# Mamba block of a decoder layer: order of the in-projection's last block and of the first scan steps

### What does this kernel compute?

```python
zxbcdt = jnp.einsum('bld,ed->ble', u, in_proj_w)
z, xBC, dt = jnp.split(zxbcdt, [D_INNER, D_INNER + CONV_DIM], axis=-1)
conv = causal_depthwise_conv(xBC, conv_w)                 # 4 taps
xBC = jax.nn.silu(conv + conv_b)
x, Bm, Cm = jnp.split(xBC, [D_INNER, D_INNER + NGROUPS * D_STATE], axis=-1)
dt = jax.nn.softplus(dt + dt_bias)
dA = jnp.exp(dt * -jnp.exp(A_log))
def step(h, inputs):
    dA_t, dt_t, B_t, x_t, C_t = inputs
    h = h * dA_t[:, :, None, None] + jnp.einsum('bh,bn,bhp->bhpn', dt_t, B_t, x_t)
    return (h, jnp.einsum('bhpn,bn->bhp', h, C_t))
y = ys + D[None, None, :, None] * x
y = rmsnorm(y * jax.nn.silu(z), ssm_norm_w)
return jnp.einsum('ble,de->bld', y, out_proj_w)
```

### Which lines change?

The dt product becomes the first fill of a block (it was the fifth), and its transposes and the addition of the bias follow the third fill. In the last block the softplus runs after the first convolution pair instead of after the second; the edge products and step 0's decay product are issued before the last z product; and VectorE's last pair is split by step 0's mask, which is issued after the first two of its six accumulating taps. The last block's SiLUs of the third pair move behind the exponential of step 1's decay, and the third pair's transposes and copies into step 1. The scan's small buffers are laid out anew so that these overlaps are allowed, two banks are exchanged, a second computation of `neg_a` is dropped, and the start of the scan waits for less. Helper functions that only move up are left out below.

```diff
--- before.py
+++ after.py
@@ -239,12 +239,14 @@
         conv = carve(work, at, CONV_TILES, BLOCK)
         at = [2 * INNER]
         decay = carve(work, at, SSM_HEADS, P)
+        at = [4 * (TAPS - 1 + BLOCK)]
+        xw = carve(work, at, SSM_HEADS, HEAD_DIM)
+        gated_junk = carve(work, at, INNER)
+        at = [CONV_TILES * (TAPS - 1 + BLOCK)]
         xdt = carve(work, at, SSM_HEADS, HEAD_DIM)
-        xw = carve(work, at, SSM_HEADS, HEAD_DIM)
         xd = carve(work, at, SSM_HEADS, HEAD_DIM)
-        gated_junk = carve(work, at, INNER)
+        cb_step = carve(work, at, BATCH, 2, P)
         gated = carve(work, at, INNER)
-        cb_step = carve(work, at, BATCH, 2, P)
         state = carve(work, at, BATCH, SSM_HEADS, HEAD_DIM)
 
         at = [CONV_TILES * (TAPS - 1 + 2 * BLOCK)]
@@ -394,7 +396,7 @@
 
 
         TILE_B, TILE_C = 0, 1
-        FILLS = [("conv", 0), ("conv", 1), ("conv", 2), ("conv", 3), ("dt", 0), ("conv", 4), ("conv", 5), ("z", 0), ("z", 1),
+        FILLS = [("dt", 0), ("conv", 0), ("conv", 1), ("conv", 2), ("conv", 3), ("conv", 4), ("conv", 5), ("z", 0), ("z", 1),
                  ("z", 2), ("z", 3)]
         FILL_BANKS = (2, 3, 7)
         WIN_SPLITS = [slice(2 * INNER, IN_PROJ), slice(INNER, 2 * INNER), slice(0, INNER)]
@@ -584,14 +586,12 @@
 
             pool.wait_ge(log_decay_ready, 1)
 
-            pool.wait_ge(w_filled, len(FILLS) * BLOCKS)
-            pool.wait_ge(dt_filled, BLOCKS)
+            pool.wait_ge(w_filled, len(FILLS) * (BLOCKS - 1))
             spread_decay(0, step_of(0, 0)[1])
-            pool.wait_ge(halo_done, (CONV_TILES // 2) * BLOCKS + 1)
-            pool.wait_ge(t_filled, 6 * BLOCKS)
-            pool.wait_ge(t_drained, 5 * BLOCKS)
+            pool.wait_ge(t_filled, 6 * BLOCKS - 2)
             skip_input(0, step_of(0, 0)[1])
             spread_decay(1, step_of(0, 1)[1])
+            pool.wait_ge(halo_done, (CONV_TILES // 2) * BLOCKS + 1)
             pool.wait_ge(edges_ready, 1)
             for c in steps(pool, 0, CHUNKS, last=1):
                 for b in range(BATCH):
@@ -601,6 +601,8 @@
                         spread_decay(n + 2, step_of(c + 1, b)[1])
                     if holds(n, 0, TILES - 1):
                         skip_input(n + 1, step_after(c, b)[1])
+                    if isinstance(n, int) and n == 1:
+                        pool.wait_ge(t_drained, 5 * BLOCKS)
 
             first = slice(0, BLOCK_TILES)
             pool.wait_ge(gated_squared, step_of(BLOCK_TILES - 1, 0)[0] + 1)
@@ -761,27 +763,28 @@
                 if f == 1 and i == TILES // 2 // BLOCK_TILES:
                     act_e.wait_ge(values_ready, BATCH)
                 act_e.wait_ge(t_filled, 6 * i + fill + 1)
+                source = bank(7 if i == BLOCKS - 1 and f == 3 else 4 + fill % 2)
                 to = cb[:, tiles, 1, :] if f == 0 else xtok[:, tiles, (f - 1) * P:f * P]
-                nc.scalar.copy(to, bank(4 + fill % 2).rearrange("p (t s) -> p t s", s=P)).then_inc(t_drained, 1)
+                nc.scalar.copy(to, source.rearrange("p (t s) -> p t s", s=P)).then_inc(t_drained, 1)
 
             split_x_high(0)
             square_x(1)
             for i in range(BLOCKS):
                 if i:
-                    drain(i, 0), silu(i - 1, 4), silu(i - 1, 5), drain(i, 1), drain(i, 2), drain(i, 3)
+                    drain(i, 0), drain(i, 1), silu(i - 1, 4), silu(i - 1, 5), drain(i, 2), drain(i, 3)
                     drain_tokens(i - 1, 3), drain_tokens(i - 1, 4)
                 else:
                     drain(i, 0), drain(i, 1), drain(i, 2), drain(i, 3)
                     split_win_high(2)
-                    nc.scalar.activation(neg_a[:, :], vec[:, VEC["a_log"]], ACT.Exp).then_inc(neg_a_exp, 1)
-                drain(i, 4), silu(i, TILE_B), silu(i, TILE_C), drain(i, 5), drain(i, 6), drain_tokens(i, 0)
+                drain(i, 4)
+                if i == BLOCKS - 1:
+                    act_e.wait_ge(dt_abs, 1)
+                    nc.scalar.activation(sp_u, sp_u, ACT.Exp, scale=-1.0).then_inc(dt_exp, 1)
+                silu(i, TILE_B), silu(i, TILE_C), drain(i, 5), drain(i, 6), drain_tokens(i, 0)
                 if i == 0:
                     square_x(2), square_x(3)
                 if i + 1 < BLOCKS:
                     split_x_high(i + 1)
-                else:
-                    act_e.wait_ge(dt_abs, 1)
-                    nc.scalar.activation(sp_u, sp_u, ACT.Exp, scale=-1.0).then_inc(dt_exp, 1)
                 silu(i, 2), silu(i, 3)
                 if i == 2:
                     act_e.wait_ge(wout_low_ready, INNER // P)
@@ -792,7 +795,6 @@
                         nc.scalar.activation(wout_high[:, k, :], wout[:, k, :], ACT.Copy,
                                              scale=vec[:, VEC["ssm_w"]][:, k:k + 1]).then_inc(wout_high_ready, 1)
                 drain(i, 9), drain_tokens(i, 2), drain(i, 10)
-            silu(BLOCKS - 1, 4), silu(BLOCKS - 1, 5), drain_tokens(BLOCKS - 1, 3), drain_tokens(BLOCKS - 1, 4)
 
 
             def split_gated_high(n):
@@ -830,11 +832,10 @@
 
 
             act_e.wait_ge(edges_filled, 1)
-            nc.scalar.activation(edges, bank(2, 3 * TILES * SSM_HEADS).rearrange("p (a t h) -> p a t h", a=3, t=TILES),
+            nc.scalar.activation(edges, bank(6, 3 * TILES * SSM_HEADS).rearrange("p (a t h) -> p a t h", a=3, t=TILES),
                                  ACT.Exp).then_inc(edges_ready, 1)
 
-            act_e.wait_ge(halo_done, (CONV_TILES // 2) * BLOCKS + 1)
-            act_e.wait_ge(t_filled, 6 * BLOCKS)
+            act_e.wait_ge(t_filled, 6 * BLOCKS - 2)
             copy_cb(0, step_of(0, 0)[1], 0)
             exp_decay(0)
             for c in steps(act_e, 0, CHUNKS, last=1):
@@ -843,16 +844,22 @@
                     before, before_tile = step_of(c, 0) if b else step_of(c - 1, 1)
                     if holds(n, 1):
                         split_gated_high(before)
-                        if holds(before, 0, STATE_STEPS):
+                        if holds(before, 1, STATE_STEPS):
                             copy_state(before, 1 - b)
                     if holds(n, 0, TILES - 1):
                         copy_cb(n + 1, step_after(c, b)[1], 1 - b)
+                    if isinstance(n, int) and n == 1:
+                        drain_tokens(BLOCKS - 1, 3), drain_tokens(BLOCKS - 1, 4)
+                        copy_state(before, 1 - b)
                     if holds(n, 1):
                         square_gated(before, before_tile)
                     if holds(n, 2):
                         drain_mixed(n - 2, step_of(c - 1, b)[1])
                     if holds(n, 0, TILES - 1):
                         exp_decay(n + 1)
+                    if isinstance(n, int) and n == 0:
+                        silu(BLOCKS - 1, 4), silu(BLOCKS - 1, 5)
+                        act_e.wait_ge(halo_done, (CONV_TILES // 2) * BLOCKS + 1)
 
             def square_hs(i):
 
@@ -1086,7 +1093,7 @@
                 nc.vector.tensor_tensor(log_parts[:, :, 1, :], log_decay, log_parts[:, :, 0, :], ALU.subtract) \
                     .then_inc(log_decay_ready, 1)
 
-            def convolve(i, m):
+            def convolve(i, m, between=None):
 
                 done = TAPS * (CONV_TILES * i + m)
                 need(dve, t_filled, 6 * (i - 1) + m + 2)
@@ -1098,6 +1105,8 @@
                                             conv_w[:, place, TAPS - 1:TAPS], conv_b[:, place:place + 1],
                                             ALU.mult, ALU.add).then_inc(taps_done, 1)
                 for k in range(TAPS - 1):
+                    if between and k == 1:
+                        between()
                     for u in range(2):
                         dve.wait_ge(taps_done, done + 2 * k + u + 1)
                         nc.vector.scalar_tensor_tensor(
@@ -1111,13 +1120,60 @@
 
                 split_low(hT_ready, hT_split, x_parts[:, i % 2, 0], x_parts[:, i % 2, 1], i)
 
...
             split_x_low(0)
             for i in range(BLOCKS):
                 tiles = slice(BLOCK_TILES * i, BLOCK_TILES * (i + 1))
-                convolve(i, TILE_B)
-                if i == 0:
-                    split_win_low(2)
-                convolve(i, 2)
                 dve.wait_ge(dt_filled, i + 1)
                 dt_rows = bank(6).rearrange("p (t s) -> p t s", s=P)[:, :, DT_ROWS]
                 nc.vector.tensor_tensor(dt[:, tiles, :], dt_rows, per_row(vec[:, VEC["dt_bias"]], BLOCK_TILES), ALU.add) \
@@ -1127,14 +1183,18 @@
                     v = dt[:, :, :].rearrange("p t h -> p (t h)")
                     nc.vector.scalar_tensor_tensor(sp_u, v, -1.0, v, ALU.mult, ALU.max).then_inc(dt_abs, 1)
 
+                convolve(i, TILE_B)
+                if i == 0:
+                    split_win_low(2)
+                if i == BLOCKS - 1:
+                    softplus()
+                convolve(i, 2)
                 dve.wait_ge(t_filled, 6 * i + 2)
```

(150 more changed lines are left out.)

### Where does the old version spend its time?

The page is one execution under the profiler, slowest core; times in us unless marked ns, Lnnn a source line. Parts: engine busy times, 40 slices in busy tenths (PEclk is TensorE's granted clock), DMA queues, the critical chain, the costliest instruction groups (busy, mean ns, idle before and its releaser), DMA issues.

```text
span 585.4 us, 9212 instructions
## 1 busy us (share of the span) xinstructions
PE 521.9 (89%) x3190; PEld 442.2 (76%) x3190; DVE 363.5 (62%) x655; ACT 268.5 (46%) x529; POOL 207.8 (35%) x195
## 2 busy tenths in 40 slices
PE   4879998499999976969999979699999989999995
PEld 3768886377887864858777877589999778988974
DVE  3798989558778768542645445437777554475433
ACT  4767767445455446521523224536566334233230
POOL 2251000467777716462725331300000024244151
PEclk9989999789999986997999999759999989999998
DMA  8600000000000033000000000000000000010111
GB/s 299 166 5 1 1 1 0 2 1 2 0 0 0 0 120 132 0 2 0 1 0 1 1 0 2 1 1 1 0 0 0 0 1 1 1 37 2 36 37 36
DMA packets 11880, 13.01 MB, mean 22 GB/s; under 512 B 5450, under 2 KB 10058, under 8 KB 11594
## 3 DMA queue, kind: packets, MB, share of 16 engines
q1 hardware_dynamic: 11850, 12.62, 6.7%
HBM read 10.35 MB, written 2.26 MB: 22 GB/s over the span
## 4 chain that ended last, share of the span: by engine, by line
PE 78%; DVE 8%; ACT 6%; issue 4%; POOL 2%; DMA 1%; SPq 0%; POOLq 0%; ACTq 0%; DVEq 0%
PE psum L1435 42%; PE psum L1621 11%; PE psum L1753 7%; PE psum L1585 5%; PE psum L1738 4%; DVE work L1103 2%; PE psum L1765 2%; PE psum L1596 2%; PE psum L1665 1%; PE psum L1474 1%; PE psum L1550 1%; POOL act_low L631 1%; DMA wide<-in_wv 1%; ACT square_junk_late L864 1%; PE psum L1776 1%
## 5 line engine op out<-in xcount | busy, mean ns | idle before, releaser
L631 POOL TENSOR_TENSOR act_low<-mlp_work,act_high 128x512 fp32r<-128x512 f32 (+1 forms) x48 | 66.7, 1394 | 106.5 <-ACT act_high L904 106.1
L1301 DVE TENSOR_TENSOR mlp_work<-mlp_work,psum 128x512 f32<-128x512 f32 x44 | 30.0, 686 | 66.3 <-PE psum L1435 52.7
L1621 PE MATMUL psum<-down_high,act_high 128*128 128x256 f32 x192 | 58.7, 306 | 7.5 <-DVE mlp_work L1270 5.2
L904 ACT CAST act_high<-mlp_work 128x512 fp32r<-128x512 f32 (+1 forms) x48 | 29.7, 620 | 63.9 <-PE psum L1621 57.7
L1621 PE MATMUL psum<-down_low,act_high 128*128 128x256 f32 x192 | 56.0, 292 | 0.0
L1621 PE MATMUL psum<-down_high,act_low 128*128 128x256 f32 x192 | 55.1, 287 | 0.0
L1103 DVE SCALAR_TENSOR_TENSOR work<-work,vec 128x512 f32<-128x512 f32 x72 | 52.1, 795 | 0.0
L896 ACT ACTIVATE mlp_work<-psum 128x512 f32<-128x512 f32 (+1 forms) x48 | 28.4, 597 | 49.5 <-PE psum L1435 49.3
L1621 PEld LDWEIGHTS psum<-down_high,act_high 128*128 128x128 f32 x192 | 37.5, 196 | 13.0 <-DVE mlp_work L1270 5.7
L1753 PEld LDWEIGHTS psum<-values,att_work 128*128 128x128 f32 (+1 forms) x320 | 41.1, 209 | 0.5 <-ACT att_work L974 0.5
L1753 PE MATMUL psum<-values,att_work 128*128 128x51 f32 (+2 forms) x320 | 41.3, 290 | 0.0
(11 more groups left out here) (190 smaller groups left out, 1329.7 us busy)
## 6 DMA issues: line engine op xcount, KB each, us to landing
stream<-in_x SPq DMA_DIRECT2D x4, 512.0 KB, 8.2
late<-in_ffn_gu SPq DMA_DIRECT2D x1, 1536.0 KB, 8.8
out<-mlp_work SPq DMA_DIRECT2D x3, 512.0 KB, 2.9
mlp_gu<-in_mlp_gu SPq DMA_DIRECT2D x1, 1408.0 KB, 11.0
wide<-in_win SPq DMA_DIRECT2D x2, 512.0 KB, 6.6
late<-in_mlp_down SPq DMA_DIRECT2D x1, 768.0 KB, 4.2
late<-in_ffn_down SPq DMA_DIRECT2D x1, 768.0 KB, 10.2
wide<-in_wout SPq DMA_DIRECT2D x1, 512.0 KB, 8.9
```

The source lines that it names most:

```text
L631: nc.gpsimd.tensor_tensor(act_low[0:rows, m, :], act[0:rows, m % 2, :], act_high[0:rows, m, :].bitcast(f32), ALU.subtract).then_inc(p.act_ ...
L904: nc.scalar.copy(act_high[0:rows, m, :], act[0:rows, m % 2, :]).then_inc(p.act_high_ready, 1)
L1301: nc.vector.tensor_tensor(act[:, m % 2, :], silu_gate[:, m % 2, :], bank(3 + 2 * (m % 2)), ALU.mult) \
L1621: last = nc.tensor.matmul(out, lhsT, rhs, start=ms[0] == 0 and k == 0, stop=ms[-1] == PAIRS - 1 and k == len(triples) - 1)
```

### How fast was the old version?

| | |
|---|---|
| time, median of 3 runs | 584.11 us (581.07 to 584.7) |
| profiled execution, its own time | 587.52 us |
| its span in the profile | 585.4 us |
| mean granted TensorE clock | 0.942 |
| PE / DVE / ACT / POOL busy over the span | 89% / 62% / 46% / 35% |
| stretch 75 to 100 us: PE, DVE, ACT, POOL busy | 22.46, 22.26, 17.93, 0.00 us; clock 1.00 |
| stretch 100 to 125 us | 16.29, 14.64, 11.12, 11.53 us; clock 0.80 |
| stretch 125 to 150 us | 25.00, 19.05, 12.37, 18.91 us; clock 1.00 |

### Faster or slower?

The edit cost 1.3% of the run time.

| | before | after |
|---|---|---|
| time, median | 584.4 us (4 runs, 581.07 to 585.67) | 590.67 us (4 runs, 590.61 to 594.41) |
| ratio, 95% interval | | 1.0134 (1.0079 to 1.0189) |
| span of the profiled execution, its clock | 585.4 us, 0.942 | 588.6 us, 0.951 |
| first, second, third intra-chunk product of the scan | 116.39, 123.14, 129.65 us | 120.97, 128.83, 137.62 us |
| last product of the scan ends | 217.00 us | 223.56 us |

What follows compares the result with a forecast made beforehand. VectorE bounds the last in-projection block, then a serial handover and a TensorE chain of 6.24 us per scan step. Later first product, steps 0 and 1 and late pairs sum to +3 to +4 us; less slack, 586.5 us, range 581.5 to 591.5.

Steps and rivals of the forecast that it cites:

- steps 0 and 1: First two scan steps: added convolution taps, SiLUs, transposes, copies, table loads and ScalarE's queue delaying step 2's exponential cost 1.5 to 2 us.
- VectorE's list did not become shorter, and what stands before the mask became longer: Last block's handover: second pair ends near 105 us, not 95.4; some 13 us of serial work follow before the first intra product.
- The late first pairs: In-projection blocks: dt first delays the last block's first pair from 85.65 to near 87.1 us; earlier blocks add up to 1 us.
- the start of the first intra product: Start of the scan: first intra-chunk product near 118 us, 1 to 2 us later than before.
- The discount: End of the sum: a little taken off +3 to +4 us for overlooked slack, giving 586.5 us.
- The strongest case for the other side: Handover: decay product and exponential finish during VectorE's third pair, hiding the mask; first step near 112 us, time 580 us.

### Why the direction was right and the size too small

**The main cause.** The kernel became slower by 6.3 us (ratio 1.0134) because the way from the last block's start to the third scan step grew by 6.19 us, from 49.41 to 55.60, and because the blocks ahead of it, with dt filled first, took 1.10 us longer; at the scan's end its trace is 6.56 us late. No single edit made it; the runs split the 6.19 us in two. With dt filled first alone, the kernel took 587.48 us (ratio 1.0078) and the way was 52.42 us, 3.01 us of the 6.19. With the early softplus as well and the old handover it was 51.98 us. The new handover, the first mask inside the third pair and that pair's SiLUs and transposes in steps 0 and 1, brought it to 55.60 us, 3.62 us more. This is shown for the stretch up to the scan. The kernels' times follow it only roughly: with the softplus alone put back behind the second pair, the third step started 5.89 us later than before and the ratio was still 1.0027, as the stretch behind the scan took 358.9 us there, at a granted clock of 0.97, against 368.4 us in before and 365.0 us in after. How much of the 6.3 us arises behind the scan is open.

**VectorE's list did not become shorter, and what stands before the mask became longer: right.** The change was read as taking transposes and a convolution pair out of the handover but leaving the mask behind a serial chain that starts at the second pair's end. In the trace after, that pair ends at 107.16 us (forecast: near 105), and the chain from there to the first intra product takes 13.81 us (forecast: some 13). What the forecast did not see is that two waits face each other: TensorE stands 7.53 us for the second pair, then VectorE stands 5.09 us for TensorE. In the kernel before, the softplus and the third pair ran while TensorE made the z products. When the z products alone were issued earlier, into TensorE's wait, the way to the first product shrank by 2.75 us, from 38.95 to 36.20; when the softplus alone was put back behind the second pair, by 2.77 us. Either restores the overlap. With the old handover the same early softplus cost nothing, 37.61 us to the first product against 37.64 without it. So ahead of the first product the early softplus and the split third pair harm only together.

**The late first pairs: nearly right.** The forecast had the last block's first pair at 87.1 us, 1.45 us late, and allowed up to 1 us more for the earlier blocks; the pair began at 88.90, with the last block's start 1.78 us late. Inside the last block its taps start 7.79 us behind that start instead of 5.87, 1.92 us more. The product of 1.40 us and the four transposes of 0.43 us that the forecast put there make 1.83; it had counted little more than the product. Of the 1.78 us, 1.10 are the change: from the first block's transposes to the same ones of the third it takes 39.50 us in the kernel before and 40.60 to 40.66 us in all seven kernels with dt first. TensorE waits there for a SiLU, 0.28 us and then 0.55 us in after, where it had no such wait before. The other 0.68 us were there at the first block already, where the seven kernels lie between 39.14 and 42.09 us and before at 40.74, so it is not shown to be the change. One collision belongs to all seven: GpSimd's normalization (L524 in after) took 3.23 us and the halo copy of VectorE beside it 1.74 us. The same two took 1.91 and 0.23 us before, when they only just met. The first of the two waits of TensorE was over before that halo copy; whether the second comes from it is not shown.

**The first step of the sum that failed: the start of the first intra product, forecast near 118 us, 1 to 2 us late, and measured at 120.97, 4.58 us late.** 1.78 us of it is the late block start, and from there the way is 2.80 us longer. Against the forecast the second pair came 0.38 us late beyond the block's lateness, and the chain behind it took 0.8 us more than 13. TensorE's lower clock is in that chain and the forecast did not name it: after the wait of 7.53 us the two z products took 4.30 us where two products at full clock, those of the block before, take 2.77, so 1.53 us more. The same holds one term on, and there the forecast put it at nothing. The first intra product itself took 3.64 us against 2.58, and the step to the second grew by 1.11 us. In all seven kernels with dt first, with the old handover and the new, that product took 3.64 to 3.68 us and the step 7.85 to 8.05 instead of 6.75. The granted clock between 116 and 130 us was 0.88 before and 0.63 after, a mix of the 1.2 and the 2.4 GHz level. The stretch by engines (length, busy us of PE, PEld, DVE, ACT and POOL, granted clock, DMA share, GB/s), of the kernel before:

```profile
116.00:130.00 14.00, 12.74 (x72) 10.33 (x72) 7.70 (x11) 4.34 (x8) 9.36 (x10) 0.88 0.00 1
```

and of the kernel after:

```profile
116.00:130.00 14.00, 8.94 (x37) 7.23 (x37) 9.47 (x12) 7.25 (x11) 5.53 (x6) 0.63 0.01 2
```

PE is busy for 8.94 us instead of 12.74 and yet its products are longer. The kernel before had a stretch at 0.50 too, from 108 to 114 us behind an idle time of 5.48 us, but from 122 us on it had 1.00; after had 0.50 from 106 to 110 us and again from 120 to 128 us. The Trainium skill, TensorE: Matmul & The Clock Gate, section "What's actually happening", has the clock set by how busy the array has been recently, with 1.2 GHz as the idle level and 2.4 GHz as the busy one; the trace agrees, with 0.50 granted behind TensorE's idle times of 7.53 and 5.15 us.

**The step that failed most, steps 0 and 1: the size too small, and the wrong link named.** The forecast was 1.5 to 2 us, with ScalarE's table loads and queue holding back step 2's exponential. Measured are 3.39 us: 1.11 of lower clock, as above, and 2.28 between the second and the third product. With both table loads taken out of these steps that last gap went from 8.79 to 8.62 us only: the loads hide in waits. With the square of step 0's tile also put ahead of the two token copies in ScalarE's order it went to 7.88. So 0.74 us of it was the order of ScalarE's queue, but toward VectorE and not toward the exponential: step 1's gate multiplication overwrites the tile that the square reads, it waited 1.26 us for it in after (1.47 with the loads taken out), and then ran into GpSimd's select and took 1.91 us instead of 0.69. Of the other 1.37 us over before, 0.88 are the eight transposes on TensorE; the rest is mostly a short idle time ahead of the inter-chunk product, put down here to the state copy that stands behind the token copies, which no run tested.

**The discount was the wrong way.** The terms as stated, 1 to 2, 1.5 to 2 and up to 1 us, add up to between 2.5 and 5; the forecast called the sum 3 to 4 us and then took "a little" off for overlooked slack, to 586.5 us, 2.4 over the 584.11 us known for the kernel before. Nothing in the rows stood behind the cut; what was overlooked were costs. With the terms as measured, 1.78 + 2.80 + 1.11 + 2.28, the third product is 7.97 us late. Part of that came back in the scan's last step (the scan ends 6.56 us late): its transposes and its last projection took 1.11 and 2.37 us at the lower clock in before, 0.66 and 1.39 in after.

**The strongest case for the other side did not come.** It had the mask hidden in the third pair and the first step at 112 us. VectorE reached the mask with four taps still to do, but waited for the exponential: the mask began at 119.49 us.

### What carries over to other kernels?

Work moved earlier on one engine helps only if the other engines' program orders still overlap it. Before moving a link ahead, list for each engine what stands before it in its own queue, and look for two engines that then wait for each other in turn; here z products that had run beside other work became 4.3 us of the path, and moving them off it gave 2.75 us back. When work is put between steps of a closed chain, ask which buffer each displaced instruction releases: two small copies ahead of the wrong instruction cost 0.74 us, two table loads 0.17. And a new idle time on TensorE is to be priced twice, once as the wait and once as the lower clock of what follows it.

### What did the runs show of the hardware that was not expected?

GpSimd and VectorE slow each other on work that is in SBUF, and short instructions show it best: the six-column halo copy took 1.74 us instead of 0.23 beside GpSimd's normalization, and the gate multiplication 1.91 instead of 0.69 beside the select. The Trainium skill, GPSIMD Engine Reference, section "Specifications", has the two engines share their SBUF interfaces, with contention where a VectorE instruction runs in a two-port mode or has two SBUF inputs. The gate multiplication, the taps (5.81 us against 4.06) and the select beside them agree with that. The halo copy lost time too, with one tensor input; whether it runs in such a mode, no run here shows.

A table load of ScalarE costs little or nothing where its queue waits anyway: it runs ahead of the wait of the activation behind it (in the kernel before, the load for dt's exponential had been over for 0.59 us when VectorE released the exponential), and two of 1.28 us in steps 0 and 1 were worth 0.17 us.
